# Second self attention and cross attentions: loads after the stores, turned rows read by ScalarE and GpSimd, clearing in parts

**Profiler page.** One profiled execution on the slowest core, in us unless ns is written; L12 is line 12 of the kernel. 1 busy time (PEld: TensorE's weight loads), 2 busy tenths in 40 slices (PEclk: granted clock), 3 DMA queues, 4 the chain that ended last, 5 costly groups with the idle time before them and its releaser, 6 DMA issues. The chain is left out here.

```text
span 2550.8 us, 37523 instructions
## 1 busy us (share of the span) xinstructions
PE 2145.6 (84%) x12718; PEld 1328.6 (52%) x12719; DVE 1300.8 (51%) x2757; ACT 1092.6 (43%) x1975; POOL 650.8 (26%) x583
## 2 busy tenths in 40 slices
PE   6899999982767978999998599994959999677886
PEld 3333333342753433444444499992348999532554
DVE  5655555246136476999984300004760540365885
ACT  3434444431321644676675244442624444325111
POOL 1238888840422033000000122220002222120111
PEclk9999999995887989999998799997979999878998
DMA  2000000002640034132211765642057666300000
GB/s 67 5 1 10 14 14 11 25 9 93 192 144 9 1 99 121 35 60 42 35 35 49 265 200 194 200 142 89 1 167 270 199 195 200 121 13 1 1 1 33
DMA packets 141939, 214.41 MB, mean 84 GB/s; under 512 B 39904, under 2 KB 97948, under 8 KB 141804
## 3 DMA queue, kind: packets, MB, share of 16 engines
q1 hardware_dynamic: 131532, 186.10, 24.8%
q0 software_dynamic: 9696, 26.49, 2.8%
q10 hardware_dynamic: 576, 0.07, 0.0%
HBM read 182.00 MB, written 30.15 MB: 83 GB/s over the span
## 5 line engine op out<-in xcount | busy, mean ns | idle before, releaser
L2958 PE MATMUL experts_up_ps<-experts_rowT,experts_w 128*128 128x128 f32 x2864 | 342.2, 278 | 0.0
L2019 DVE TENSOR_REDUCE heads_part_max<-heads_shared_ps 128x1 f32<-128x512 f32 x512 | 319.0, 683 | 31.5 <-PE heads_shared_ps L1833 24.6
L2958 PEld LDWEIGHTS experts_up_ps<-experts_rowT,experts_w 128*128 128x128 f32 x2864 | 334.1, 195 | 0.3
L1978 ACT ACTIVATE heads_probs<-heads_score_ps 128x1024 f32<-128x1024 f32 x256 | 249.8, 1022 | 102.9 <-PE heads_score_ps L1863 102.9
L3122 DVE TENSOR_TENSOR experts_y<-experts_down_ps,experts_b_now 128x256 f32<-128x256 f32 x78 | 33.1, 425 | 490.0 <-PE experts_down_ps L2968 489.9
L1331 POOL TENSOR_TENSOR core_xT<-core_xT,heads_probs 128x1024 f32<-128x1024 f32 (+1 forms) x112 | 263.9, 2356 | 25.2 <-ACT heads_probs L1504 11.8
L3026 ACT ACTIVATE experts_hT<-experts_up_ps,experts_b_now 128x128 f32<-128x128 f32 x624 | 223.1, 368 | 47.9 <-PE experts_up_ps L2958 10.7
L1543 DVE TENSOR_REDUCE heads_part_max<-heads_shared_ps 128x1 f32<-128x512 f32 x256 | 164.5, 686 | 145.1 <-PE heads_shared_ps L1373 145.0
L2907 POOL DMA_INDIRECT y_dram<-experts_y,experts_index x101 | 102.0, 1010 | 454.8 <-DVE experts_y L3122 408.2
L1504 ACT ACTIVATE heads_probs<-heads_score_ps 128x1024 f32<-128x1024 f32 x128 | 131.1, 1024 | 177.1 <-PE heads_score_ps L1400 177.1
L2968 PE MATMUL experts_down_ps<-moe_w,experts_hT 128*128 x808 | 184.4, 379 | 0.0
(11 more groups left out here) (571 smaller groups left out, 3498.8 us busy)
## 6 DMA issues: line engine op xcount, KB each, us to landing
experts_w<-in_L_ffn_W SPq DMA_DIRECT2D x39, 1024.0 KB, 5.1
experts_w<-in_L_ffn_w SPq DMA_DIRECT2D x39, 1024.0 KB, 5.1
experts_w<-in_L_ffn_W SPq DMA_DIRECT2D x23, 512.0 KB, 3.9
experts_w<-y_dram SPq DMA_DIRECT2D x20, 512.0 KB, 8.4
experts_b_now<-in_L_ffn_b SPq DMA_DIRECT2D x78, 128.0 KB, 2.9
heads_q<-l_queries SPq DMA_DIRECT2D x32, 256.0 KB, 7.5
l1f_w<-in_L_ffn_W SPq DMA_DIRECT2D x8, 1024.0 KB, 11.1
moe_w<-in_L_ffn_w SPq DMA_DIRECT2D x8, 1024.0 KB, 10.7
```

What stands on the lines that cost most here:

```text
L1978: act.activation(probs[:, t % SLOTS_OF_PROBS, i, :, :], score_ps[:, i, :, :], ACT.Exp, scale=SC).then_inc(exp_done, 1)
L2019: dve.tensor_reduce(part_max[:, part % 2, 2 * tile + i, s, x:x + 1], bank, AX.X, ALU.max).then_inc(shared_read, 1)
L2958: done = pe.matmul(up_ps[:, f % 4, 0:SLOT], w1_sb[:, u, c, f * P:(f + 1) * P], rowT[:, u % 2, c, :], start=(c == 0), stop=(c == DC - 1))
```

**Starting point.**

| | before |
|---|---|
| median of 3 runs | 2554.68 us (2547.97 to 2564.26) |
| profiled execution, time / span | 2552.61 us / 2550.8 us |
| granted TensorE clock, mean of the span | 0.92 |
| busy: TensorE / VectorE / ScalarE / GpSimd | 84% / 51% / 43% / 26% |

**Task.**

```python
# second self attention: h = layernorm(x), 16 heads of 16, B = 2, S = 1024
q, k, v = split(h @ w_qkv + b_qkv, 3)
scores = einsum('bqhd,bkhd->bhqk', q, k) / sqrt(16)
o = einsum('bhqk,bkhd->bqhd', softmax(scores), v)
x = x + o @ w_o + b_o

# cross attentions (first: with key mask and biases; third: neither): 77 keys of a context
score = einsum('bhqd,bhkd->bhqk', q, k) / sqrt(16)      # first one: -1e30 where masked
x = x + einsum('bhqk,bhkd->bhqd', softmax(score), v)    # first one: @ Wo + bo
```

**Patch.** In the self attention all 16 units are stored before the first loads of q and k (they stood after the eighth unit); the maxima begin at unit 8 instead of 4, two to a unit or v tile, and VectorE makes the first narrow copies of eight units instead of four; GpSimd clears the first half of `values` at the start and the second half after its last unit, each with its ones. Turned maxima and turned sums are copied from PSUM by ScalarE; GpSimd splits the maxima and scales the sums, and VectorE keeps the reduces and the reciprocal. ScalarE copies a part's sums ahead of the next step's exponentials instead of between them. In the cross attentions the tile of maxima is cleared in four parts between the casts of q, the first part once the keys are prepared, and the second 512 columns of q are projected among the first jobs.

```diff
 # cross_attention, GpSimd
-            pool.memset(minus_max[:], 0.0).then_inc(cleared, 1)
+            def clear_max(m):
+                pool.memset(minus_max[:, 4 * m:4 * (m + 1), :], 0.0).then_inc(max_cleared, 1)
             for n in range(2 * PARTS):
...
                 pool.tensor_copy(q16[:, part, x:x + 512], qT[:, part, x:x + 512]).then_inc(narrowed, 1)
+                if g == DC - 1:
+                    if m == 0:
+                        pool.wait_ge(prepared, 1)
+                        clear_max(0)
+                    if m + 1 < T // 512:
+                        clear_max(m + 1)
 # TensorE
             queries(0)
-            queries(1)
             if soft:
...
-                        if m + 2 < T // 512 and 1 <= x <= DC * DC:
-                            query(m + 2, (x - 1) // DC, (x - 1) % DC)
+                        if m + 1 < T // 512 and x < DC * DC:
+                            query(m + 1, x // DC, x % DC)
 # VectorE
-                dve.wait_ge(cleared, 5 if key_mask is not None else 3)
...
+                    if job % 8 == 0:
+                        dve.wait_ge(max_cleared, job // 8 + 1)
 # quad_attention
-    for j in range(FIRST_UNITS, UNITS):
-        beside[j], first = first[0:2], first[2:]
-    for t in range(NT):
-        n = 1 + t % 2
-        beside[UNITS + t], first = first[0:n], first[n:]
+    LATE = 2 * FIRST_UNITS
+    for j in range(LATE, UNITS + NT):
+        n = 3 if TURN in (first[0][0], first[1][0]) else 2
+        beside[j], first = first[0:n], first[n:]
 # SyncE
-                if j == 2 * FIRST_UNITS - 1:
-                    for u in range(2):
-                        sp.wait_ge(high_out[u], 16 * FIRST_UNITS // 2)
-                        sp.wait_ge(low_out[u], 16 * FIRST_UNITS // 2)
-                    load(0)
+            for u in range(2):
+                sp.wait_ge(high_out[u], 16 * FIRST_UNITS // 2)
+                sp.wait_ge(low_out[u], 16 * FIRST_UNITS // 2)
+            load(0)
             load(1)
 # GpSimd
+            def take(item):
+                part = item[1]
+                if item[0] == TURN:
+                    pool.wait_ge(raw_copied, part + 1)
+                    if part:
+                        pool.wait_ge(max_loaded[(part - 1) % 2], 16 * MAX_LOADS * ((part - 1) // 2 + 1))
+                    pool.tensor_copy(max_parts[:, 0, :], max_raw[:]).then_inc(max_high, 1)
+                    pool.wait_ge(max_high, part + 1)
+                    pool.tensor_tensor(max_parts[:, 1, :], max_raw[:], max_parts[:, 0, :].bitcast(F32),
+                                       ALU.subtract).then_inc(max_ready, 1)
+                    return
...
+                pool.wait_ge(rsum_done, part + 1)
+                pool.tensor_tensor(rows[:, :, :, y, :, :], turned[:, :, :, :, 0:HD16],
+                                   rsum[:].unsqueeze(4).to_broadcast([P, 4, 2, 2, HD16]),
+                                   ALU.mult).then_inc(folded, 1)
+            clear(0)
             for j in range(UNITS):
-                if j == FIRST_UNITS:
-                    pool.memset(values[:, 0:H16, :, :], 0.0).then_inc(cleared, 1)
-                if j == 2 * FIRST_UNITS:
-                    pool.memset(values[:, H16:2 * H16, :, :], 0.0).then_inc(cleared, 1)
                 take_low(j)
-            pool.wait_ge(cleared, 2)
-            pool.memset(values[:, :, :, HD16:HD16 + 1], 1.0).then_inc(cleared, 1)
+            clear(1)
             for t in range(NT):
...
+            for t in range(-1, STEPS + 1):
+                for item in work_at[t]:
+                    if item[0] != PEAK:
+                        take(item)
 # TensorE, before it writes a bank again
-                    pe.wait_ge(shared_read, used - BANKS + 1)
+                    pe.wait_ge(bank_copied if by_scalar[used - BANKS] else shared_read, reads[used - BANKS])
 # ScalarE
+            def take(item):
+                used = number[item]
+                bank = shared_ps[:, used % BANKS, :]
+                act.wait_ge(shared_done, used + 1)
+                if item[0] == TURN:
+                    if item[1]:
+                        act.wait_ge(max_ready, item[1])
+                    act.activation(max_raw[:], bank[0:QUAD * PT, 0:P], ACT.Copy).then_inc(raw_copied, 1)
+                    act.wait_ge(raw_copied, item[1] + 1)
+                else:
+                    if item[1]:
+                        act.wait_ge(folded, item[1])
+                    act.activation(turned_sb[:], bank, ACT.Copy).then_inc(turned_copied, 1)
+                    act.wait_ge(turned_copied, item[1] + 1)
+                act.sem_inc(bank_copied, 1)
...
             for t in range(STEPS):
+                if t > 1 and t % BT == 1:
+                    copy(t // BT - 1)
                 for i in range(2):
...
-                    if i == 0 and t > 1 and t % BT == 1:
-                        copy(t // BT - 1)
+                for item in work_at[t]:
+                    if item[0] != PEAK:
+                        take(item)
 # VectorE: TURN gone, and of FOLD this is left, a step later
+            def invert(part):
+                turned = turned_sb[:].rearrange("p (s a i w) -> p s a i w", s=4, a=2, i=2)
+                dve.wait_ge(turned_copied, part + 1)
+                dve.reciprocal(rsum[:], turned[:, :, :, :, HD16]).then_inc(rsum_done, 1)
```

More of the change, by code:

```diff
@@ L410, in cross_attention @@
         k_copied, v_copied, q_copied = st.sem("k_copied"), st.sem("v_copied"), st.sem("q_copied")
-        cleared, narrowed = st.sem("cleared"), st.sem("narrowed")
+        cleared, narrowed, max_cleared = st.sem("cleared"), st.sem("narrowed"), st.sem("max_cleared")
         peak_done, peak_read = st.sem("peak_done"), st.sem("peak_read")
@@ L516, in _ @@
                         x = job - 8 * m
-                        if m + 2 < T // 512 and 1 <= x <= DC * DC:
-                            query(m + 2, (x - 1) // DC, (x - 1) % DC)
+                        if m + 1 < T // 512 and x < DC * DC:
+                            query(m + 1, x // DC, x % DC)
             else:
+                queries(1)
                 queries(2)
@@ L1683, in quad_attention @@
             count += 1
+    by_scalar, reads = [], []
+    for item in number:
+        by_scalar.append(item[0] != PEAK)
+        reads.append(by_scalar.count(by_scalar[-1]))
     first = list(work_at[-1])
     beside = {}
-    for j in range(FIRST_UNITS, UNITS):
-        beside[j], first = first[0:2], first[2:]
-    for t in range(NT):
-        n = 1 + t % 2
-        beside[UNITS + t], first = first[0:n], first[n:]
+    LATE = 2 * FIRST_UNITS
+    for j in range(LATE, UNITS + NT):
+        n = 3 if TURN in (first[0][0], first[1][0]) else 2
+        beside[j], first = first[0:n], first[n:]
     scalar_by = [0]
     for j in range(UNITS):
-        scalar_by.append(scalar_by[-1] + (1 if j < FIRST_UNITS else 2))
+        scalar_by.append(scalar_by[-1] + (1 if j < LATE else 2))
     with Stage(nc, name) as st:
@@ L1716, in quad_attention @@
         sums = st.sb("sums", [P, HALVES, 512])
+        max_raw = st.sb("max_raw", [QUAD * PT, P])
+        turned_sb = st.sb("turned", [P, 512])
         rsum = st.sb("rsum", [P, 4, 2, 2])
@@ L1734, in quad_attention @@
         score_done, exp_done, value_done = st.sem("score_done"), st.sem("exp_done"), st.sem("value_done")
+        bank_copied, raw_copied, turned_copied = st.sem("bank_copied"), st.sem("raw_copied"), st.sem("turned_copied")
+        folded = st.sem("folded")
         sums_copied, rsum_done = st.sem("sums_copied"), st.sem("rsum_done")
@@ L1805, in take_low, with clear @@
                                    ALU.subtract).then_inc(low_done, 1)
+            def take(item):
[9 more added lines that the diff above has]
+                    return
+                g, half = part // HALVES, part % HALVES
+                b, c, y = place(g)
+                turned = turned_sb[:].rearrange("p (s a i w) -> p s a i w", s=4, a=2, i=2)
+                rows = out[:, b * BT + 4 * half:b * BT + 4 * (half + 1), c * P:(c + 1) * P].rearrange(
+                    "p s (a y i w) -> p s a y i w", a=2, y=2, w=HD16)
+                pool.wait_ge(rsum_done, part + 1)
+                pool.tensor_tensor(rows[:, :, :, y, :, :], turned[:, :, :, :, 0:HD16],
+                                   rsum[:].unsqueeze(4).to_broadcast([P, 4, 2, 2, HD16]),
+                                   ALU.mult).then_inc(folded, 1)
+            def clear(b):
+                of = values[:, b * H16:(b + 1) * H16, :, :]
+                pool.memset(of, 0.0).then_inc(cleared, 1)
+                pool.wait_ge(cleared, 2 * b + 1)
+                pool.memset(of[:, :, :, HD16:HD16 + 1], 1.0).then_inc(cleared, 1)
+            pool.wait_ge(masks_done, 5)
+            clear(0)
             for j in range(UNITS):
-                if j == FIRST_UNITS:
-                    pool.memset(values[:, 0:H16, :, :], 0.0).then_inc(cleared, 1)
-                if j == 2 * FIRST_UNITS:
```

(60 more changed lines are left out.)

**Forecast.** The prediction took VectorE to bound the second self attention's loop. It summed 22 (loop) + 4 (ahead of it) + 5 and 2 (first and third cross attention) - 1 (last fold) = 32 us and, allowing for other waits, forecast 2526 us, between 2511 and 2543 us.

**After the run.** Run time went down by 0.63%.

| | before | changed |
|---|---|---|
| median (7 runs each) | 2560.32 us | 2543.75 us (2532.55 to 2551.89) |
| ratio, changed / before | | 0.9937, 95% interval 0.9911 to 0.9964 |
| profiled execution, time / span | 2552.61 / 2550.8 us | 2546.15 / 2544.4 us |

The account below looks back on a forecast made before the run.

Parts of the forecast that it names:

- VectorE is the bound: Second self attention's 128 steps: VectorE sets the pace, reducing for 288.2 us and waiting 25.5 us for TensorE's products.
- 22 us of saving there: Self attention's loop: 15 us from operations taken off VectorE and 7 us from the earlier copy of sums.
- Fifteen microseconds of work off VectorE, 15 us less time: Self attention's loop: dropping sum scaling (6.8 us), maxima cast (4.0 us) and their difference (4 us) saves 15 us.
- 7 us for copying a part's sums ahead of the next exponential: Self attention's loop: ends most of TensorE's 13.6 us of waits; counted as 7 us, partly the same as VectorE's waits.
- Ahead of the loop, 12 us from the stores and the clearing, less 8 us of new delay: Self attention before its loop: two slow casts go, about 12 us; later split and loads delay maxima; 4 us remain.
- First cross attention, maxima 8 us earlier, 3 us given back: Eight small VectorE operations (9.50 us beside the clearing) get short; the moved projection gives 3 us back; saves 5 us.
- Third cross attention, 2 us saved: Third cross attention: saves 2 us in the same way as the first.
- The last fold, 1 us more: Self attention's last fold, over two more engines, costs 1 us.
- The rival, slower because the maxima miss their step: Self attention's loop: maxima late in each of 16 parts, 3 us each, 48 us lost, 2571 us; slower by over 1%: 0.05.

**Why the prediction was wrong.**

The forecast was 2526 us, 28.7 us under the 2554.68 us of the three runs known then; the kernel took 2543.75 us, 16.6 us under the 2560.32 us of seven runs of the kernel before. The direction was right. The failed step is "VectorE is the bound" of the self attention's loop (its 128 steps, first to last exponential), and with it 22 us of saving there; the loop saved 11.8 us (357.2 to 345.4 us). That it came so near is in part luck: 15 us of the 22 were worth nothing, and the other 7 were worth 14.

- *Fifteen microseconds of work off VectorE, 15 us less time.* It was worth nothing. TensorE paces the loop: with half of every reduce taken away a part of eight steps still took 21.48 of 21.96 us, and VectorE waited 104.6 us for products; with half of the maxima's products taken away it fell to 20.78 us. With the relief of VectorE and without it a part was equally long, as long as the copy named next stood in the same place (21.96 and 21.95 us, or 22.91 and 22.87 us). VectorE was 92% busy in the stretch that has maxima (302.6 of 329.5 us), but TensorE 95% (312.9 us), and a forecast had to look at both. The Trainium skill's page "Perfetto Trace Analysis", section "Identifying the Most-Contended Engine", ranks engines by occupancy, but says of TensorE that matmul busy time does not tell how close to its limit it is and that its headroom is judged by the FLOPs it does against its peak, or by the busy share of its weight loads. That share was 47% here (156.3 of 329.5 us), under VectorE's 92%; the trials with half the work decided, and they put TensorE first, as the two busy times do.
- *7 us for copying a part's sums ahead of the next exponential.* This is the main cause of the measured gain, and it was mis-sized. The kernel before with this alone had a loop of 343.0 us, 14.2 us less, and a total of 0.9938 of the kernel before; the change without it had 360.1 us and 0.9983. TensorE's wait of 13.6 us for that copy stood in the profile before, and here, on the engine that paces, it came back whole; it was halved because it was counted as part of VectorE's waits. The rest of the change cost the loop 2.4 us (345.4 against 343.0). Of these 1.7 us lie in the first two steps (6.5 against 4.8 us), at a granted clock of 0.50 (1.2 GHz) instead of 1.00: TensorE had stood still for the first maxima just before. In two trials that issued the loads of the first maxima earlier the clock was at 1.00 again within 3 us of the first exponential, or had not fallen, and the first part of the loop took 20.7 us instead of 22.4 us.
- *Ahead of the loop, 12 us from the stores and the clearing, less 8 us of new delay.* The first half held: the last step of the preparation, the bias of the last v tile, starts 9.5 us sooner in its stage. But 1.3 us remained, not 4. The forecast blamed the split of the first maxima, which GpSimd does after the last value bias. Issuing their loads 8.2 us earlier brought the first score only 1.0 us forward. The loads of q and k were the cause: moved behind the stores, 20 of them stand together ahead of the four small loads of the maxima, at a DMA share of 1.0, and TensorE waits 7.46 us for those four. With ten of them issued after the small ones the time to the first exponential fell by 7.6 us more, to 75.1 us, and the whole kernel took 2529.85 us, 0.9882 of the kernel before (0.9843 to 0.9921); the total fell by more than these 7.6 us, and 4.5 us of that lay, in the profiled executions, in the second cross attention, whose code is the same. The page "DMA: Bandwidth & Descriptors" of the Trainium skill, section "Queues, rings and completion order", says that each DMA engine consumes the descriptors of a ring in their order; this trial agrees.
- *First cross attention, maxima 8 us earlier, 3 us given back.* Right: the maxima began 9.2 us earlier in the stage, the eight small VectorE operations took 2.11 us instead of 9.50, and the stage lost 6.2 us. The stage took 127.4 instead of 133.6 us; in five further traces with the changed cross attentions it took 123.2 to 127.6 us, and 131.9 us in another with the old ones.
- *Third cross attention, 2 us saved.* It grew by 1.8 us. Nothing small ran there beside the old clearing but two operations, and the new first clearing (1.8 us, after the casts of q) stands right ahead of the first reduce, which came 0.7 us sooner. From the first to the last reduce it then took 30.6 instead of 27.4 us, with four more half projections among the jobs. In the other traces with the changed code the stage took 107.5 to 108.6 us, in another with the old code 106.6 us, so the size is not settled, but no saving shows.
- *The last fold, 1 us more.* Right: 6.8 instead of 6.0 us.
- *The rival, slower because the maxima miss their step.* It did not come: the loop's groups show no wait of TensorE for the rows of maxima after the first one.

**What to carry to other kernels.**

Where two engines are both over 90% busy in a stretch, find out which one paces by halving the work of each in a trial, before work is moved off either; here the other's relief turned into idle time (13.8 us). A wait in front of the engine that paces was worth its full length here (13.6 us of waits, 14.2 us of time), so count it first. When large loads are moved together, look at what small transfer is issued behind them and who waits for it.

**What was not expected of the hardware.**

GpSimd's clearing stops some of VectorE's operations and not others. A cast that takes 0.43 us took 3.78 us beside a clearing of 3.52 us, and two scalings of k took 4.69 us in the third cross attention before (0.80 us without the clearing); but reduces out of PSUM kept their 0.80 us beside the second of the changed kernel's two clearings ahead of the first maxima of a cross attention (3.66 us together). The Trainium skill's page "SBUF — State Buffer", section "Who interferes with whom", says that casts and tensor-scalar operations can hold or wait for a port pair that VectorE shares with GpSimd for a whole instruction and that a tensor reduce never does; these rows agree. A clearing moved to where VectorE only reduces did not lengthen these reduces; the first of them still waited for its own part of the cleared tile (2.90 and 5.20 us in the two cross attentions).

While TensorE stood still for 7.46 us for the first maxima, its granted clock went from 1.00 to 0.70 and 0.50, 1.2 GHz, and the first eight value products of the loop took 1.68 us instead of the 1.07 of the kernel before; in the kernel with ten of the large loads issued after the small ones, which had no such wait, it stayed at 1.00. With the maxima's loads alone issued 8.2 us earlier TensorE still stood still for 7.42 us and its clock fell to 0.50 too, but it was back at 1.00 when those eight products came, and they took 1.07 us.
